# Row transfers cut into 112 and 13, and a counting ring read once per four pairs, in a two-layer graph network

### What does this kernel compute?

```python
x = x + gnn0(layernorm(x), src, dst)     # two SAGE layers: h @ W_self + mean(h[src]) @ W_neigh + b, relu between
x = x + ffn0(layernorm(x))               # x @ w_ffn + bias, w_ffn unfolded from small factors
x = x + gnn1(layernorm(x), src, dst)     # h = x @ W; e = exp(-leaky_relu(al[src] + ar[dst]))
                                         # elu(segment_sum(e * h[dst]) / (segment_sum(e) + eps))
x = x + moe(layernorm(x))                # rmsnorm, router, top 2 of 8 experts, silu(gate) * up, down
```

### What does the change do?

Every transfer of a 125-row tile by `dma_start` is cut in two, rows 0 to 111 and rows 112 to 124, and the semaphore it raises counts 32 instead of 16. In the counting loop both engines read the ring position and wait once for four pairs. The transposes of the counts are placed one step earlier among the products and the counts; those of the last tile stand inside its own second product, and go to a buffer of their own (`by_dst_last`). In the stage's preparation the window bounds are computed before the edge columns are converted, with a wait after nearly each operation.

```diff
+LANDED = 32
+def move_rows(eng, to, rows, landed):
+    for part in (slice(0, 112), slice(112, P)):
+        eng.dma_start(to[part], rows[part]).then_inc(landed, 16)
...
-                sp.dma_start(d.x_own[:, :], node_rows(self.residual, t)).then_inc(self.x_loaded, 16)
+                move_rows(sp, d.x_own[:, :], node_rows(self.residual, t), self.x_loaded)
...
                 with dve.Fori(begin, end, STEP) as c:
+                    quarter = dve.snap(dve.snap(done) & (RING - STEP))
+                    dve.wait_ge(hot_free, dve.snap(done) + STEP)
+                    columns, rows = hot_column[:, bass.ds(quarter, STEP), :], hot_row[:, bass.ds(quarter, STEP), :]
+                    of_column, of_row = column_no[:, bass.ds(c, STEP)], rows_of[:, bass.ds(c, STEP)]
                     for h in range(STEP):
-                        slot = dve.snap((dve.snap(done) & (RING - STEP)) + h)
-                        dve.wait_ge(hot_free, dve.snap(done) + (h + 1))
...
+                        dve.tensor_scalar(columns[:, h, 0:P], iota[:, 0:P], of_column[:, h:h + 1], None, ALU.is_equal)
+                        dve.tensor_scalar(rows[:, h, :], iota[:, :], of_row[:, h:h + 1], None, ALU.is_equal).then_inc(hot_ready, 1)
                     dve.reg_add(done, done, STEP)
...
-                with pe.Fori(begin, end, STEP) as c:
+                with pe.Fori(begin, end, STEP):
+                    quarter = pe.snap(pe.snap(done) & (RING - STEP))
+                    columns, rows = hot_column[:, bass.ds(quarter, STEP), :], hot_row[:, bass.ds(quarter, STEP), :]
+                    pe.wait_ge(hot_ready, pe.snap(done) + STEP)
                     for h in range(STEP):
-                        slot = pe.snap((pe.snap(done) & (RING - STEP)) + h)
-                        pe.wait_ge(hot_ready, pe.snap(done) + (h + 1))
...
+                        pe.matmul(bank[0:P, 0:WQ], columns[:, h, 0:P], rows[:, h, :],
                                   start=False, stop=False).then_inc(hot_free, 1)
                     pe.reg_add(done, done, STEP)
...
                     turn(t + 1, 1)
+                    round_before(1)
                     count(1, q)
-                    round_before(1)
+                    round_before(2)
                     products(t, u, 1)
-                    round_before(2)
                     count(2, q)
                 else:
                     count(3, q)
+                    round_before(0)
                     products(t, u, 0)
                     if more:
                         turn(t + 1, 0)
-                    round_before(0)
+                    round_before(1)
                     count(4, q)
-                    round_before(1)
-                    products(t, u, 1)
                     round_before(2)
+                    if more:
+                        products(t, u, 1)
+                    else:
+                        products(t, u, 1, range(0, K // 2))
+                        for r in range(2):
+                            round_of(t, u, q, r)
+                        products(t, u, 1, range(K // 2, K))
+                        round_of(t, u, q, 2)
...
             tiles(pe, step)
-            for r in range(3):
-                round_of(T - 1, 1, T // 2 - 1, r)
```

More of the change, by code:

```diff
@@ L69, in node_rows @@
     return x[bass.ds(t * P, P), :]
+LANDED = 32
+def move_rows(eng, to, rows, landed):
+    for part in (slice(0, 112), slice(112, P)):
+        eng.dma_start(to[part], rows[part]).then_inc(landed, 16)
 def load_counts(eng, counts, counts_by_src, done, t):
-    eng.dma_start(counts[:, :, :].bitcast(F32),
-                  counts_by_src[bass.ds(t, 1), :, :, :].rearrange("o s k d -> (o s) k d")).then_inc(done, 16)
+    move_rows(eng, counts[:, :, :].bitcast(F32), counts_by_src[bass.ds(t, 1), :, :, :].rearrange("o s k d -> (o s) k d"), done)
 class Dense:
@@ L190, in out_stored @@
     def out_stored(self, eng, t):
-        eng.wait_ge(self.y_stored, 16 * (t + 1))
+        eng.wait_ge(self.y_stored, LANDED * (t + 1))
     def banks_free(self, eng, u):
@@ L203, in store @@
         sp.wait_ge(self.y_ready, 2 * t + 2)
-        sp.dma_start(node_rows(self.out, t), self.d.y[:, :]).then_inc(self.y_stored, 16)
+        move_rows(sp, node_rows(self.out, t), self.d.y[:, :], self.y_stored)
     def sync(self, sp):
@@ L264, in tile @@
                     if j == 0:
-                        pool.wait_ge(self.x_loaded, 16 * t + 16)
+                        pool.wait_ge(self.x_loaded, LANDED * t + LANDED)
                         pool.tensor_tensor(d.x_own[:, :], d.x_own[:, :], d.bias_row[:, :], ALU.add).then_inc(self.x_biased, 1)
@@ L327, in add @@
                 dve.wait_ge(self.own_ready, 2 * t + 2)
-                dve.wait_ge(self.y_stored, 16 * t)
+                dve.wait_ge(self.y_stored, LANDED * t)
             dve.tensor_tensor(d.y[:, j * H:(j + 1) * H], d.own[u][j][0:P, :], d.mean[j][:, :], ALU.add).then_inc(self.y_ready, 1)
@@ L350, in neighbours @@
         def neighbours(t, u, first, pair=None):
-            pe.wait_ge(self.counts_loaded[u], 16 * (t // 2 if pair is None else pair) + 16)
+            pe.wait_ge(self.counts_loaded[u], LANDED * (t // 2 if pair is None else pair) + LANDED)
             ahead = first and u == 0 and self.before is not None
@@ L468, in out_stored @@
         u, pair = (t % 2, t // 2) if isinstance(t, int) else t
-        eng.wait_ge(self.y_stored[u], 16 * pair + 16)
+        eng.wait_ge(self.y_stored[u], LANDED * pair + LANDED)
     def banks_free(self, eng, u):
@@ L494, in load @@
                 self.before.out_stored(sp, (u, pair))
-        sp.dma_start(self.d.x[u][:, :], node_rows(self.rows, t)).then_inc(self.x_loaded[u], 16)
+        move_rows(sp, self.d.x[u][:, :], node_rows(self.rows, t), self.x_loaded[u])
     def store_xt(self, sp, t, u):
@@ L545, in bias_of @@
         if self.result == "residual":
-            pool.wait_ge(self.x_loaded[u], pair * 16 + 16)
+            pool.wait_ge(self.x_loaded[u], pair * LANDED + LANDED)
             if not (isinstance(pair, int) and pair == 0):
@@ L567, in gpsimd @@
             if self.after is not None:
-                pool.wait_ge(self.before.y_stored, 16 * T)
+                pool.wait_ge(self.before.y_stored, LANDED * T)
                 pool.dma_start(self.d.att_row[:, :, :].rearrange("p c n -> p (c n)"),
@@ L659, in store_y @@
             act.wait_ge(self.y_ready, 2 * t + 2)
-            act.dma_start(node_rows(self.out, t), self.d.ffn_y[u][:, :]).then_inc(self.y_stored[u], 16)
+            move_rows(act, node_rows(self.out, t), self.d.ffn_y[u][:, :], self.y_stored[u])
     def scalar(self, act):
@@ L676, in scalar @@
             for u in range(2):
-                act.wait_ge(self.before.y_stored[u], 16 * (T // 2))
+                act.wait_ge(self.before.y_stored[u], LANDED * (T // 2))
         self.result_high(act, 0, 0)
@@ L694, in stats_of @@
         d = self.d
-        dve.wait_ge(self.x_loaded[u], 16 * (pair + 1))
+        dve.wait_ge(self.x_loaded[u], LANDED * (pair + 1))
         if not self.normalize:
@@ L740, in result_of @@
                     dve.wait_ge(self.biased_ready, t + 1)
-                    dve.wait_ge(self.y_stored[u], 16 * pair)
+                    dve.wait_ge(self.y_stored[u], LANDED * pair)
                 dve.tensor_tensor(d.ffn_y[u][:, cols], d.own[u][j][0:P, :], d.biased[u][:, cols], ALU.add).then_inc(self.y_ready, 1)
@@ L794, in turn @@
         else:
-            pe.wait_ge(self.x_loaded[u], 16 * (pair + 1))
+            pe.wait_ge(self.x_loaded[u], LANDED * (pair + 1))
         if isinstance(t, int) and t == 0:
@@ L951, in count_project_phase @@
         hot_column = local("hot_column", [128, RING, P + 3], F16)
+        local.at = max(local.at, RAW_AT + 4 * D * (const.SLOTS + 1))
+        by_dst_last = Map(nc, local.at, name)("by_dst_last", [P, N])
         row_in = [local(f"row_in{i}", [128, COLUMNS]) for i in range(3)]
@@ L958, in count_project_phase @@
         zeros = local("zeros", [128, 128], F16)
+        assert local.at >= RAW_AT + 4 * D * (const.SLOTS + 1) + 4 * N
         deg_parts = [local(f"deg_parts{i}", [P, 3]) for i in range(2)]
@@ L1066, in load_x @@
             def load_x(t, u):
-                sp.dma_start(x[u][:, :], node_rows(rows, t)).then_inc(x_loaded[u], 16)
+                move_rows(sp, x[u][:, :], node_rows(rows, t), x_loaded[u])
             def store_by_src(t, u, q):
                 sp.wait_ge(by_src_ready, parts_done(u, q))
-                sp.dma_start(counts_by_src[bass.ds(t, 1), :, :, :].rearrange("o s k d -> (o s) k d"),
-                             by_src[u][:, :, :].bitcast(F32)).then_inc(src_stored[u], 16)
+                move_rows(sp, counts_by_src[bass.ds(t, 1), :, :, :].rearrange("o s k d -> (o s) k d"),
+                          by_src[u][:, :, :].bitcast(F32), src_stored[u])
             def store_by_dst(t):
                 sp.wait_ge(by_dst_ready, 3 * t + 3)
```

(84 more changed lines are left out.)

26 lines of the change are left out of this document (removed).

### What did one profiled run look like?

How to read it: one execution, slowest core, us unless ns; L and a number is a source line. 1 busy time by engine, 2 the same in 40 slices (tenths; PEclk the granted TensorE clock), 3 DMA queues, 4 the chain that set the end, 5 groups by cost and what they waited for, 6 DMA issues and landing times. The chain is left out here.

```text
span 1739.0 us, 24878 instructions
## 1 busy us (share of the span) xinstructions
PE 1533.0 (88%) x7515; PEld 1278.8 (74%) x7516; DVE 673.6 (39%) x1335; ACT 434.3 (25%) x675; POOL 427.5 (25%) x532
## 2 busy tenths in 40 slices
PE   4988893899999999999999999599981599979996
PEld 3556563677778877777788788599871599979995
DVE  6766652000032240000643665465446333453411
ACT  2122222000021120000200311245542144544421
POOL 1000000111105863222322000234223133332322
PEclk9888897899999999999999999799985699989998
DMA  4233336232346455333532310222223466686334
GB/s 162 66 118 124 128 107 234 104 107 106 124 147 228 153 181 171 139 130 125 179 128 85 120 39 21 93 82 108 108 104 120 148 172 182 185 271 167 77 73 83
DMA packets 62799, 226.05 MB, mean 130 GB/s; under 512 B 17273, under 2 KB 18125, under 8 KB 60575
## 3 DMA queue, kind: packets, MB, share of 16 engines
q1 hardware_dynamic: 44744, 159.43, 26.0%
q0 software_dynamic: 9856, 35.66, 8.6%
q10 hardware_dynamic: 8148, 30.29, 5.4%
HBM read 148.40 MB, written 76.97 MB: 130 GB/s over the span
## 5 line engine op out<-in xcount | busy, mean ns | idle before, releaser
L810 PE MATMUL dense_own<-wh,dense_xt 128*125 128x512 f32 x480 | 192.6, 401 | 0.1
L811 PE MATMUL dense_own<-wl,dense_xt 128*125 128x512 f32 x480 | 190.0, 396 | 0.0
L812 PE MATMUL dense_own<-wh,dense_xt 128*125 128x512 f32 x480 | 189.8, 395 | 0.0
L329 DVE TENSOR_TENSOR dense_y<-dense_own,dense_mean 125x512 f32<-125x512 f32 x40 | 25.8, 686 | 360.2 <-PE dense_own L372 335.0
L370 PE MATMUL dense_own<-wh,dense_xt 128*125 128x512 f32 x320 | 128.8, 402 | 25.7 <-DMA dense_xt<-xt 25.7
L372 PE MATMUL dense_own<-wh,dense_xt 128*125 128x512 f32 x320 | 127.7, 399 | 0.0
L371 PE MATMUL dense_own<-wl,dense_xt 128*125 128x512 f32 x320 | 127.5, 399 | 0.0
L1905 PE MATMUL att_acc<-gh,att_ph 125*125 125x342 f32 x300 | 99.8, 333 | 14.0 <-DVE att_pl L1842 14.0
L294 ACT ACTIVATE dense_mean<-dense_agg,const_dinv 125x512 f32<-125x512 f32 x36 | 22.8, 685 | 335.0 <-PE dense_agg L364 299.7
L812 PEld LDWEIGHTS dense_own<-wh,dense_xt 128*125 128x125 f32 x480 | 89.2, 186 | 23.0
L810 PEld LDWEIGHTS dense_own<-wh,dense_xt 128*125 128x125 f32 x480 | 89.2, 186 | 22.5 <-DVE dense_xt L730 0.5
(11 more groups left out here) (317 smaller groups left out, 3449.9 us busy)
## 6 DMA issues: line engine op xcount, KB each, us to landing
dense_xt<-xt SPq DMA_DIRECT2D x20, 1000.0 KB, 5.2
expert_up_raw<-in_gate_up_t SPq DMA_DIRECT2D x16, 1056.0 KB, 5.1
xt<-neigh_xt SPq DMA_DIRECT2D x10, 1000.0 KB, 11.3
xt<-dense_xt SPq DMA_DIRECT2D x10, 1000.0 KB, 9.3
dense_x<-x SPq DMA_DIRECT2D x20, 500.0 KB
const_raw<-in_w_self ACTq DMA_DIRECT2D x16, 512.0 KB, 5.5
expert_down_raw<-in_down_t SPq DMA_DIRECT2D x16, 512.0 KB, 11.5
counts_by_src<-neigh_by_src SPq DMA_DIRECT2D x10, 610.4 KB
```

The costliest lines, as they stand in the source:

```text
L810: pe.matmul(d.own[u][j][0:P, :], d.xt[u][:, 0, k, :], d.wh[:, k, cols], start=k == 0, stop=False)
L811: pe.matmul(d.own[u][j][0:P, :], d.xt[u][:, 0, k, :], d.wl[:, k, cols], start=False, stop=False)
L812: return pe.matmul(d.own[u][j][0:P, :], d.xt[u][:, 1, k, :], d.wh[:, k, cols], start=False, stop=k == K - 1)
```

### How long did it take before?

| stretch or item | from the profile |
|---|---|
| TensorE busy, whole span | 1533.0 us (88%) |
| VectorE busy, whole span | 673.6 us (39%) |
| 100 to 250 us (counting): TensorE busy | 42.76, 42.28 and 47.46 of 50 us each |
| 250 to 300 us (end of counting, first aggregation): TensorE busy | 28.17 of 50 us |
| 300 to 350 us: TensorE busy | 39.41 of 50 us |
| 1300 to 1380 us (end of attention, routing): TensorE busy | 19.9 of 80 us |
| 8 counting matmuls in a row, from 256.97 us | 2.04 us |
| `dense_xt<-xt` loads, 1000 KB over 128 partitions, issue to landing | 5.2 us, median |
| VectorE's wait for `att_x` in 1290 to 1420 us | 9.1 us, once |

### What did the forecast say?

It took TensorE, fed by VectorE, to bound counting and 125-row transfers to bound stage ends. Savings of 15, 22 and 12 us, less about 2, made 47 us: 1691 us forecast, between 1662 and 1718.

### Faster or slower?

The edit saved 5.0% of the run time.

The changed kernel takes 1649.72 us (median of 4 runs, 1645.61 to 1650.53) against 1736.31 us before: a ratio of 0.9496, 95% interval 0.9473 to 0.9520, so 86.6 us less. That is faster, as forecast, but by nearly twice the 47 us of the sum, and outside its range. The profiled execution of the changed kernel took 1645.61 us, the lowest of its four; its span is 1643.9 us.

The account below looks back on a forecast made before the run.

Parts of the forecast that it names:

- the sum: Whole kernel, on TensorE's path: gains of 15, 22 and 12 us, 49 together, less about 2 for issues and waits: 47.
- For most of them, next to a busy TensorE, this is worth nothing: Row transfers at stage ends: cutting saves some 9 us per transfer, but most run beside busy TensorE and gain nothing.
- the ring: Counting stage: reading the ring position once for four pairs saves 75 ns on each of 200 pairs, 15 us.
- The way into the dense phase: Start of first aggregation: 22 of 28.8 us of waits saved, as the last tile's count transposes run among its products.
- The end of the attention: VectorE's 9.1 us wait for the load of x and the last store's 9.0 us: together 12 us saved.
- A cut transfer was taken at about 5 us: Transfers of 125 rows at stage ends: about 5 us each once cut, against 14.4 us for a 500 KB store.
- The way to the slower side: Counting: TensorE waits about 1.2 us for four pairs in some 50 quarters, 60 us, giving 1751 us; slower had chance 0.04.

### Why was the prediction right in direction and wrong in size?

**The main cause.** A transfer of 125 rows ran on about a third of the DMA engines, and that cost the kernel 75 us: with the cut into 112 and 13 rows alone, and everything else as before, it takes 1664.93 us against 1739.74. The whole change brings 86.6 us (1736.31 to 1649.72). Windows of the kernel before, first with two stores of counts in flight, then with the stores of two tiles of 500 KB, and nothing else (us; busy time of TensorE, its weight load, VectorE, ScalarE, GpSimd, with counts of instructions; granted clock, DMA share, GB/s):

```profile
102.00:104.00 2.00, 0.00 (x0) 0.00 (x0) 0.70 (x4) 0.00 (x0) 1.09 (x4) 0.50 0.38 83
...
1152.00:1154.00 2.00, 2.00 (x17) 1.98 (x16) 1.93 (x3) 0.51 (x1) 0.00 (x0) 1.00 0.32 115
1154.00:1156.00 2.00, 2.00 (x15) 2.00 (x14) 1.92 (x5) 0.00 (x0) 0.32 (x2) 1.00 0.31 125
```

and the same two kinds of stores in the kernel with the transfers cut and nothing else changed:

```profile
120.00:122.00 2.00, 2.00 (x11) 1.57 (x10) 1.55 (x6) 0.30 (x1) 0.00 (x0) 1.00 1.02 262
...
1084.00:1086.00 2.00, 2.00 (x15) 2.00 (x14) 0.67 (x1) 2.00 (x4) 0.00 (x0) 1.00 0.89 281
```

A share of 0.32 of 16 engines is five. Cut, the stores fill the engines nearly or wholly and move two to three times as much (262 against 83 GB/s, and 281 against 115 to 125). With the cut into 63 and 62 rows the changed kernel took 1942.43 us, against 1712.12 with the transfers whole, so it is the row count that matters, and not that there are two shorter transfers. The Trainium skill (DMA: Bandwidth & Descriptors, section on why a DMA increments its semaphore by 16 and not by 1) has the rule: a transfer uses the largest number of engines up to 16 that divides the slowest dimension of both its sides, which is the rows here. That makes, as an estimate by this rule, 5 engines for 125 rows, 16 and 13 for 112 and 13, and 9 and 2 for 63 and 62. The traces agree: the share is 0.32 for 125 rows and falls to 0.13, about two of 16, with 63 and 62; and if each engine adds one small packet, the extra packets come out, 24 = 16 + 13 - 5 for each transfer cut in the one way and 6 = 9 + 2 - 5 in the other.

**"For most of them, next to a busy TensorE, this is worth nothing": this step failed.** The forecast put faster transfers at nothing in the counting stage and gave that stage 15 us, all of it for the ring. The stage lost 38.3 us from the start of its first counting window to that of its last (213.4 to 175.1), and the cut of the transfers alone took 22.1 of them. TensorE's 42 to 47 busy us in 50 hid where the stage was held. Cutting only the counts' stores took 21.3 us off the windows; cutting only the loads of x took 4.2, though it ended VectorE's waits for x entirely. The chain is one of order: ScalarE, before it evicts the next count transposes, waits until the buffer is stored; the eviction of the projection's result stands behind that in ScalarE's stream, VectorE's subtraction (`gl`) waits for it, and the one-hot operands stand behind that. The waits in the windows of the kernel before (us in total, times, longest):

```profile
ACT neigh_by_dst L1170 <- DMA counts_by_dst<-neigh_by_dst: 30.1, 4, 7.6
...
DVE gl L1266 <- ACT gh L1175: 17.2, 8, 3.8
...
DVE neigh_stats L1245 <- DMA neigh_x<-in_x: 10.0, 6, 2.6
```

With the stores cut, ScalarE's waits for the buffer fell to 16.6 us and VectorE's for ScalarE's copy of the result (`gh`) to 7.7 us. The late operands then cost twice, by the idle time and by the clock. The kernel before, in the columns of the windows above (TensorE's busy time stands right behind the length of the window, the granted clock third from the end):

```profile
98.00:100.00 2.00, 0.67 (x3) 0.23 (x2) 0.31 (x2) 0.66 (x2) 0.00 (x0) 1.00 0.32 118
100.00:102.00 2.00, 0.38 (x1) 0.10 (x1) 1.44 (x4) 0.00 (x0) 0.00 (x0) 0.97 0.42 94
102.00:104.00 2.00, 0.00 (x0) 0.00 (x0) 0.70 (x4) 0.00 (x0) 1.09 (x4) 0.50 0.38 83
104.00:106.00 2.00, 1.91 (x4) 0.68 (x4) 1.49 (x7) 0.00 (x0) 0.00 (x0) 0.50 0.58 158
...
110.00:112.00 2.00, 2.00 (x6) 1.56 (x5) 1.48 (x6) 0.00 (x0) 0.00 (x0) 0.50 0.32 129
```

Once in each pair of tiles TensorE stood nearly still for 5 us, and for about 10 us the granted clock was 0.50, which is 1.2 GHz, the lower of its two levels. In the stretch shown VectorE also waits 2.2 us for x; but with the loads of x cut that wait is gone and the standstill is still there (TensorE busy 0.38 of 2 us in 96 to 98 us), while with the stores cut TensorE is busy at least 1.17 us of every 2 between 90 and 200 us. Over the windows the granted clock was 0.89 before, 0.94 with the stores cut, 0.96 with all transfers cut and 0.98 with the whole change. The 22.1 us of the cut alone divide into 12.3 us of TensorE's idle time (22.6 to 10.3) and 9.8 us of its busy time for the same instructions (190.8 to 181.0). That the lower clock is the whole of the busy part was not shown.

**The ring: the reason was right, the size a little low.** 15 us were forecast for reading the ring position once in four pairs. With the position read and waited for at each pair again, the changed kernel takes 1665.84 us, about 16 us more, and its counting windows 19.4 us more, 97 ns for each of 200 pairs. By the ring, the weight load's idle time for issue falls from 32.4 to 14.5 us. VectorE's operations are hardly shorter (344 ns both times, 255 against 260); what goes is idle time between them, in which the engines wait for nothing that the profile shows and which the register work fits.

**The way into the dense phase: the size was right by luck, the reason wrong.** From the start of the last counting window to the first product with the transposed rows 22 us less were forecast and 21.2 measured (53.8 to 32.6 us). The forecast saw slow stores there, but gave the gain to the last tile's transposes, run among its products into a buffer of their own. With the cut alone, and those transposes at the old place, the way is 32.5 us; with them moved and the transfers whole it is 58.1 us, and TensorE waits 20.1 us for the counts and 17.9 us for the transposed rows. The slow stores and loads were the whole of it; the cut of the counts' stores alone gives 13.4 us (40.4 us left).

**The end of the attention: the size was near, the place mostly wrong.** 12 us were forecast for two waits at its end: VectorE's 9.1 us for the last load of x, and SyncE's 9.0 us for the last store. Attention and routing, to the first expert, lost 15.1 us (261.1 to 246.0), and 12.2 with the cut alone. But 9.9 of the 15.1 lie between the first and the last start of a product of the attention (172.4 to 162.5 us), and 5.2 behind it (88.7 to 83.5). The last store now holds SyncE 3.3 us. The last load of x was nearly hidden: VectorE's addition of x starts 3.7 us after the last of these products starts before and 2.9 us after it now, since VectorE waits 11.1 us for ScalarE where it waited 9.1 us for the load.

**A cut transfer was taken at about 5 us: somewhat long.** A store of 500 KB that held SyncE 14.4 us holds it 3.1 us in two parts, 11.3 us less where some 9 were forecast.

**What the sum left out.** The time to the first counting window is 5.8 us shorter (43.4 to 37.6), and the second aggregation with the projection before it 6 to 11 us (328.6 against 334.6 to 339.9 us in the traces that leave its transfers whole).

**The way to the slower side did not happen.** The forecast's rival was that waits for four pairs at a time would cost TensorE 60 us. Its waits for the one-hot operands were 12.5 us before and 9.8 us after. The effect is there, at a ninth of that price: with the transfers cut and the operands waited for pair by pair they are 2.8 us, so waiting for four pairs adds 7.0 us, less than the ring gives back.

**The parts overlap.** The cut alone brings 74.8 us, the rest of the change alone 27.6 (1712.12 us against 1739.74), together 86.6 and not 102.4. One reason can be read from the traces: the new placing of the transposes also takes ScalarE's waits for the stored buffer from 30.1 to 3.4 us with whole transfers, so whichever comes second finds most of them gone. That the whole 16 us lie there was not shown.

### What carries over to other kernels?

Look at the DMA share while a single transfer runs: a flat 0.3 says that few engines carry it, and then a cut by rows is worth a try, as into 112, a multiple of 16, and 13 here. Choose the row counts and do not just halve: 63 and 62 rows cost 230 us more than no cut (1942.43 against 1712.12 us). And an engine that is 90% busy in a stage can still be held by a store, through a second engine's in-order stream; read who waits for the buffer before calling a transfer free.

### What was not expected of the hardware?

- A cut transfer, though it is issued twice, is not always dearer to issue. Issuing a whole store of counts by source took SyncE 3.17 to 5.03 us behind a store by destination, and both parts together 1.58 to 2.08 us. Elsewhere the cut is dearer: the first and the last of the ten, 0.27 and 0.38 us whole, took 0.77 and 0.78 us, a store by destination went from 0.28 to about 0.96 us, and a load of x from 0.29 to about 1.6 us. The timeline of SyncE's queue (start us, us) of the kernel before, and then of the one with the cut alone:

```profile
97.49 0.28 SPq L1077 DMA_DIRECT2D counts_by_dst<-neigh_by_dst  x1
99.45 4.46 SPq L1072 DMA_DIRECT2D counts_by_src<-neigh_by_src  x1
```

```profile
94.57 0.97 SPq L78 DMA_DIRECT2D counts_by_dst<-neigh_by_dst  x2
96.06 1.58 SPq L78 DMA_DIRECT2D counts_by_src<-neigh_by_src  x2
```

- Transfers that stay whole gain too: with only the stores of counts cut, the load of x was no longer waited for in the windows, though it still went as one transfer of 125 rows.
